# Second cross attention: weight low parts on VectorE, stack ones ahead of ScalarE's row, later context blocks through ScalarE's queue

### What does this kernel compute?

```python
def _L1_xattn_ref(query, key, value, mask, Wq, bq, Wk, bk, Wv, bv, Wo, bo):
    B, L, D, H = (4, 1024, 512, 16)
    DK = D // H
    ...
    q = proj(query, Wq, bq)
    k = proj(key, Wk, bk)
    v = proj(value, Wv, bv)
    scale = 1.0 / jnp.sqrt(jnp.asarray(DK, q.dtype))
    score = jnp.einsum('bhqd,bhkd->bhqk', q, k) * scale
    m = mask[:, None, :, :]
    score = jnp.where(m == 0, jnp.asarray(-1000000000.0, score.dtype), score)
    p = jax.nn.softmax(score, axis=-1)
    x = jnp.einsum('bhqk,bhkd->bhqd', p, v)
    ...
    return x @ Wo.T + bo

x = x + _L1_xattn_ref(_layernorm(x, axis=-1), ctx_1024, ctx_1024, mask_Bx1xS2_ik0, ...)
```

### Which lines change?

The low parts of the key and value weights are computed by VectorE, around the scaling of the query bias, and no longer by GpSimd. ScalarE writes the ones of stack slots 4 to 7 in one go before the row, and no longer one per step at steps 5 to 8. Context blocks 4 and later are loaded by DMAs issued from ScalarE's queue, block 4 at step 9 (was 5) and block `i + 5` at step `16 i + 13` (was `16 i + 10`), and no longer from SyncE's. Their split into high and low parts begins four steps later.

```diff
--- before.py
+++ after.py
@@ -2371,10 +2371,6 @@
                 u, s = divmod(n, NT)
                 if s == 10 and u + 1 < 4 * B:
                     queries(u + 1)
-                if n == 5:
-                    features(4)
-                if n % 16 == 10 and n // 16 + 5 < 4 * B:
-                    features(n // 16 + 5)
                 for j in range(4):
                     if n % 64 == (25, 25, 30, 34)[j] and n // 64 + 1 < B:
                         mask(4 * (n // 64 + 1) + j)
@@ -2401,9 +2397,6 @@
             pool.wait_ge(ones_ready, 1)
             for c in range(C):
                 low(0, c)
-            for k in range(2):
-                pool.wait_ge(w_hi_done, k + 1)
-                pool.tensor_tensor(w_lo[:, k], wst[:, k], w_hi[:, k], ALU.subtract).then_inc(w_lo_done, 1)
             for c in range(C):
                 low(1, c)
             for n in range(LAST):
@@ -2419,8 +2412,8 @@
                         pool.wait_ge(pv_mm, m - 2)
                     pool.tensor_tensor(p_lo[:, m % 3, :], p32[:, m % 2, :], p_hi[:, m % 3, :], ALU.subtract)\
                         .then_inc(plo_done, 1)
-                if n % 4 == 2 and n >= 8 and (n - 8) // 16 + 4 < 4 * B:
-                    low((n - 8) // 16 + 4, (n - 8) // 4 % 4)
+                if n % 4 == 2 and n >= 12 and (n - 12) // 16 + 4 < 4 * B:
+                    low((n - 12) // 16 + 4, (n - 12) // 4 % 4)
 
         @block.scalar
         def _(act):
@@ -2460,6 +2453,13 @@
                 act.activation(ks[3 * DH1:P, i].rearrange("p h (a n) -> p (h a) n", n=P),
                                onesb[3 * DH1:P, :].unsqueeze(1).to_broadcast([DH1, 16, P]), ACT.Copy)\
                    .then_inc(stack_ones, 1)
+
+            def features(n):
+                act.wait_ge(chi_done, C * (n - 1))
+                act.wait_ge(clo_done, C * (n - 1))
+                b, j = n // 4, n % 4
+                act.dma_start(cT[:, n % 2], t["ctxT"][b].rearrange("(c p) s -> p c s", p=P)[:, :, j * 512:(j + 1) * 512])\
+                   .then_inc(ct_in[n % 2], 16)
 
             norm.scalar(act)
             turn.scalar(act, ps, HT)
@@ -2477,10 +2477,14 @@
             for g in range(QUADS):
                 act.activation(q_hi[:, g, :], q32[:, g, :], ACT.Copy).then_inc(q_hi_done, 1)
             act.wait_ge(w_lo_done, 2)
+            for i in range(4, KR):
+                stack_slot_ones(i)
             act.wait_ge(q_lo_done, QUADS)
             for n in range(LAST):
-                if 5 <= n < 9:
-                    stack_slot_ones(n - 1)
+                if n == 9:
+                    features(4)
+                if n % 16 == 13 and n // 16 + 5 < 4 * B:
+                    features(n // 16 + 5)
                 m = n - C1LAG
                 if 0 <= m < N:
                     if m % 64 == 0:
@@ -2593,11 +2597,17 @@
                 dve.wait_ge(back_mm, b + 1)
                 dve.tensor_tensor(X[:, b, :], X[:, b, :], ps[:, bank_o(b), :], ALU.add).then_inc(res_done, 1)
 
+            def weights_low(k):
+                dve.wait_ge(w_hi_done, k + 1)
+                dve.tensor_tensor(w_lo[:, k], wst[:, k], w_hi[:, k], ALU.subtract).then_inc(w_lo_done, 1)
+
             norm.vector(dve, step, Hn, X)
             for c in range(C):
                 high(0, c)
+            weights_low(0)
             dve.wait_ge(bq_in, 16)
             dve.tensor_scalar(bqs[:], bq[:], DH1 ** -0.5, None, ALU.mult).then_inc(bq_ready, 1)
+            weights_low(1)
             dve.wait_ge(vec_in, 48)
             dve.tensor_scalar(kcol[:], mcol32[:], 0.0, None, ALU.not_equal).then_inc(kcol_ready, 1)
             dve.wait_ge(kcol_ready, 1)
@@ -2626,8 +2636,8 @@
                     key_low(G)
                 if n < 8:
                     high(2 + n // 4, n % 4)
-                if n % 4 == 1 and n >= 8 and (n - 8) // 16 + 4 < 4 * B:
-                    high((n - 8) // 16 + 4, (n - 8) // 4 % 4)
+                if n % 4 == 1 and n >= 12 and (n - 12) // 16 + 4 < 4 * B:
+                    high((n - 12) // 16 + 4, (n - 12) // 4 % 4)
                 if n % NT == 11 and 3 <= n // NT + 1 < 4 * B:
                     zero_row(n // NT + 1)
                 b, s = divmod(n, 4 * NT)
```

### What did one profiled run look like?

One profiled execution on the slowest core, in us unless ns is written; L12 is line 12 of the kernel. 1 busy time (PEld: TensorE's weight loads), 2 busy tenths in 40 slices (PEclk: granted clock), 3 DMA queues, 4 the chain that ended last, 5 costly groups with the idle time before them and its releaser, 6 DMA issues. The chain is left out here.

```text
span 2481.0 us, 57984 instructions
## 1 busy us (share of the span) xinstructions
PE 2265.0 (91%) x22147; PEld 1477.5 (60%) x22147; DVE 1838.4 (74%) x3392; ACT 1590.9 (64%) x2938; POOL 1135.0 (46%) x903
## 2 busy tenths in 40 slices
PE   6999999999999999998887799995789999998696
PEld 3456656665566656665454577772567677676452
DVE  6778878887888867777655799995777777767437
ACT  5556666666666666665363599983367777788523
POOL 3446676567666665545100000003367677656420
PEclk9999999999999999998899699997899999999797
DMA  6323432223322321124330799984544433333202
GB/s 209 104 56 91 127 92 63 68 85 108 93 71 73 106 76 40 43 61 156 111 128 26 247 360 363 363 320 145 163 125 122 132 117 121 99 92 126 88 1 87
DMA packets 247252, 313.59 MB, mean 126 GB/s; under 512 B 63152, under 2 KB 171568, under 8 KB 246080
## 3 DMA queue, kind: packets, MB, share of 16 engines
q1 hardware_dynamic: 243024, 301.75, 37.7%
q10 hardware_dynamic: 3312, 6.03, 0.6%
q0 software_dynamic: 640, 2.10, 0.3%
HBM read 226.23 MB, written 47.91 MB: 110 GB/s over the span
## 5 line engine op out<-in xcount | busy, mean ns | idle before, releaser
L587 POOL TENSOR_TENSOR a_late<-a_late 128x512 bf16<-128x512 f32 x272 | 316.1, 1162 | 357.7 <-ACT a_late L645 356.9
L986 PE MATMUL ps<-w,a_xhi 128*128 128x512 bf16 x1088 | 413.8, 380 | 5.5 <-POOL a_xlo L560 5.5
L987 PE MATMUL ps<-w,a_xhi 128*128 128x512 bf16 x1088 | 413.7, 380 | 0.0
L988 PE MATMUL ps<-w,a_xlo 128*128 128x512 bf16 x1088 | 413.5, 380 | 0.0
L2420 POOL TENSOR_TENSOR a_plo<-a_p,a_phi 128x512 bf16<-128x512 f32 x256 | 306.7, 1198 | 174.3 <-ACT a_phi L2457 165.3
L611 ACT ACTIVATE a_kraw<-ps 128x256 f32<-128x256 f32 x272 | 104.2, 383 | 368.7 <-PE ps L988 366.9
L2552 DVE CUSTOM_DVE_ANT_0 a_junk<-ps,a_biasrow 128x512 bf16<-128x512 f32 x256 | 176.1, 688 | 113.5 <-PE ps L2692 110.5
L2452 ACT ACTIVATE a_p<-ps,a_mcol 128x512 f32<-128x512 f32 x256 | 174.8, 683 | 83.0 <-PE ps L2710 75.3
L723 DVE TENSOR_TENSOR a_v<-ps,a_v 128x256 bf16<-128x256 f32 x272 | 114.4, 421 | 149.3 <-ACT a_v L613 147.6
L737 DVE SCALAR_TENSOR_TENSOR a_kraw<-a_kraw,a_rn 128x1024 f32<-128x1024 f32 (+1 forms) x80 | 154.2, 1928 | 73.3 <-POOL a_rn L544 73.3
L544 POOL TENSOR_TENSOR a_rn<-a_rn,a_power 128x16 f32<-128x16 f32 (+1 forms) x80 | 204.0, 2550 | 6.7
(11 more groups left out here) (496 smaller groups left out, 6977.0 us busy)
## 6 DMA issues: line engine op xcount, KB each, us to landing
e_wst<-in_L_ffn_W SPq DMA_DIRECT2D x46, 2048.0 KB, 10.3
a_ks<-a_khi SPq DMA_DIRECT2D x256, 64.0 KB, 2.0
a_ks<-a_klo SPq DMA_DIRECT2D x256, 64.0 KB, 2.0
a_ct<-in_ctxT SPq DMA_DIRECT2D x16, 1024.0 KB, 6.8
a_ks<-k1h_d SPq DMA_DIRECT2D x128, 128.0 KB, 2.5
xa<-in_ctx SPq DMA_DIRECT2D x8, 1024.0 KB, 6.0
a_xn<-in_ctx SPq DMA_DIRECT2D x8, 1024.0 KB, 5.8
k1h_d<-a_khi SPq DMA_DIRECT2D x64, 128.0 KB, 2.0
```

What stands on the lines that cost most here:

```text
L587: pool.tensor_tensor(p_lo[:, m % 3, :], p32[:, m % 2, :], p_hi[:, m % 3, :], ALU.subtract)\
L986: pe.matmul(out, x_hi[:, c, tile], w_hi[:, c, g, :], start=(c == 0), stop=False)
L987: pe.matmul(out, x_hi[:, c, tile], w_lo[:, c, g, :], start=False, stop=False)
L988: last = pe.matmul(out, x_lo[:, c, tile], w_hi[:, c, g, :], start=False, stop=(c == C - 1))
```

### How fast was the old version?

| | us |
|---|---|
| median of 3 runs | 2470.45 (2467.92 to 2483.75) |
| the profiled execution's own time | 2482.76 |
| its span, first to last instruction | 2481.0 |
| TensorE busy | 2265.0 (91%) |
| VectorE busy | 1838.4 (74%) |
| ScalarE busy | 1590.9 (64%) |
| GpSimd busy | 1135.0 (46%) |
| mean granted TensorE clock | 0.961 |

### Faster or slower?

The edit hardly moved the run time (-0.31%).

| | before | after |
|---|---|---|
| median of 22 runs each, us | 2473.1 (2464.0 to 2483.8) | 2466.88 (2460.8 to 2474.3) |
| ratio after to before | | 0.9969 (95% interval 0.9959 to 0.998) |
| span of the profiled execution, us | 2481.0 | 2467.6 |
| granted TensorE clock in it | 0.961 | 0.966 |

The change makes the kernel 0.31% faster, 7.7 us of 2473 by the ratio. Ratios are made of undisturbed executions alone: a few others took longer, up to 9311 us, at the two kernels timed last and at the kernel before beside them, and the ratios leave them out. The two profiled spans differ by more (13.4 us), but 5.7 us of that lie ahead of the stage that changed: its first TensorE instruction is at 1719.55 before and at 1713.81 after, and nothing ahead of it was touched. So times inside the stage are counted from that instruction here.

A forecast was written before the change was run, and what follows sets the result against it. The prediction took TensorE to bound the stage, busy almost throughout. From 2470.5 us it subtracted 3 us for the head and 4 us for key waits, giving 2463.5 us, range 2455 to 2472.

The forecast's parts named there:

- GpSimd's subtractions slow VectorE beside them: Head: beside GpSimd's 8.12 us, bias scaling takes 3.88 us and two mask reads 4.64; without it some 0.2 and 1.5.
- The first k32, the first block of keys that VectorE takes over, comes 3 us earlier: Head: VectorE nets about 3 us, so k32 comes about 3 us earlier and TensorE's 6.75 us stall shrinks by as much.
- The head wins 3 us net: Head of the stage: VectorE's earlier k32, less the ones' delay, plus the second pair's return, taken as 3 us net.
- The ones delay the first k_hi and give something back at the second value copy: ScalarE before the row: ones take 7.4 us to 1748.9, so k_hi starts as late as before; the second pair comes back.
- Leaving SyncE's queue gives 4 us of key waits back: Row: 1 MB loads no longer directly ahead of key stores; 4 us of TensorE's 11.9 us key waits come back.
- Moving the splits four steps later costs nothing: Row: starting the context blocks' high and low splits four steps later was expected to have no visible cost.
- TensorE stalls visibly only in the head: Whole stage: TensorE busy almost throughout, visible stalls only in the head, the longest there 6.75 us before the second key block.
- The way to the other side, late exponents and competing transfers: Row: load issues, each perhaps 1 us on ScalarE, delay exponents; 12 loads compete with key transfers; nothing won, 2479 us.

### Why was the prediction right in its time and partly wrong in its reasons?

The forecast was 7 us less, 2463.5 us in 2455 to 2472. The timed ratio of 0.9969 (0.9959 to 0.998) is 7.7 us less, with a median of 2466.9 us. The gain has two main causes of about the same size. One is that GpSimd's subtractions no longer run beside VectorE in the head: with the weights' low parts alone on VectorE the kernel was 4.4 us faster (ratio 0.9982, 0.9966 to 0.9999). The other is that the context loads start at a later step of the pipeline and meet the key stores less: with the loads and their splits alone changed the kernel was 4.4 us faster as well (0.9982, 0.9969 to 0.9995), with TensorE's key waits down from 11.9 to 8.5 us, and with only the steps changed, the loads still on SyncE's queue, 10.4 us (0.9958, 0.9941 to 0.9975). Writing the ones ahead of the row brought nothing: with them back in the row the changed kernel had the same ratio, 0.9969.

- **GpSimd's subtractions slow VectorE beside them: right.** In the kernel before, VectorE's 128x4 bias scaling took 3.88 us beside GpSimd's 8.12 us of low parts and two mask reads took 4.64 us; in the changed kernel 0.16 and 0.89 us. The low parts cost VectorE 2.70 + 2.29 us. The Trainium skill, page SBUF — State Buffer, section "SBUF: two separate sides", says that VectorE and GpSimd share a port pair which an instruction of one, where it needs it, holds for its whole length while the other is blocked; this case agrees: the 128x4 scaling took about as long as one of GpSimd's subtractions (4.08 us).
- **The first k32, the first block of keys that VectorE takes over, comes 3 us earlier: right.** It went from 29.4 to 26.2 us into the stage.
- **The head wins 3 us net: the term was sized too small.** The first row of maxima came 5.4 us earlier (73.3 to 67.9), with the low parts alone changed just as much. The sum counted stalls only and left out the clock behind them. After its 6.75 us stall TensorE ran 128x512 matmuls in 0.63 us, at 1.2 GHz, for 4 us; after the 1.05 us stall of the changed kernel they took 0.38 us, at 2.4 GHz. From 20 us into the stage to that row the granted clock rose from 0.87 to 0.96, and to 1.00 with the low parts alone. With these alone TensorE's waits in its first 75 us of the stage, apart from the first, fell by 3.1 us (13.2 to 10.1), so about 2.3 of the 5.4 us are left for the clock; this is a difference and not a measurement, since no run changed the clock alone.
- **The ones delay the first k_hi and give something back at the second value copy: the first half right, the second wrong.** The first k_hi started 30.3 us into the stage before and 31.1 us after, and TensorE got a new stall of 3.57 us, with 3.2 us of slow matmuls behind it. The second value copy came at 37.8 us instead of 40.6, but with the low parts alone changed, the ones still in front of it, at 37.3 us. The cost stayed hidden too: 2.2 us at the first maximum, 0.4 us at the first row.
- **Leaving SyncE's queue gives 4 us of key waits back: this is the step that failed.** In the changed kernel the key waits fell by 2.4 us (11.9 to 9.5), and what helped was the later step that came with the other queue. With only the steps changed and the loads still on SyncE's queue the kernel was 10.4 us faster, and the changed kernel with its loads put back on SyncE's queue had a ratio of 0.9935 (0.9918 to 0.9952), below that of the change. At step 10 of 16 the 1 MB load and the query loads stood ahead of the key stores, and the low key store then took 4.8 us in the median and up to 8 us, against 1.7 us over all blocks. At step 13 on SyncE the load follows the read back of the keys and the next low store is mostly 3 to 7 us away; TensorE's key waits in the stage fall from 11.9 to 3.7 us with the low parts moved and to 4.6 us without. At step 13 on ScalarE the load mostly starts 0.8 us ahead of a low key store, the store takes 5.0 us in the median, and the waits fall only to 9.5 us. The Trainium skill, page DMA: Bandwidth & Descriptors, section "Rules for kernel authors", says that DMAs of different issuing engines run on the same 16 engines and interleave, so that spreading them brings no bandwidth; this case agrees: the low key store took 5.0 us in the median beside a load in the other queue and 4.8 us beside one in its own.
- **Moving the splits four steps later costs nothing: nothing speaks against it.** They were not moved alone, but no view of TensorE's waits names a split of the row in any of the kernels, and the kernel with steps and splits alone moved was faster.
- **TensorE stalls visibly only in the head: not so.** In the kernel before it waited 9.0 us for keys past its first 75 us in the stage, up to 3.4 us at a time, and the second cause above lies there.
- **The way to the other side, late exponents and competing transfers: the second half is real.** An issue lasts 0.37 us in ScalarE's stream and not 1 us, but the transfers did compete. Beside the same steps on SyncE's queue this took about half of the gain and not all of it. With the loads two steps later in ScalarE's stream the key waits fell to 2.6 us and the waits for the exponents' low parts rose from 8.1 to 11.6 us, with no clear gain in time (ratio 0.9961 against 0.9969); whether the issue in ScalarE's stream causes these waits was not isolated.

That the time came out right is partly luck: the head was worth more than forecast, and the loads were worth about the 4 us of the forecast, but for another reason.

What stays open is how the two parts add up. In single profiled executions they bring 6.3 and 8.0 us at the last row of maxima, and together 7.8. The timed ratios, which are less precise than that difference, are compatible with plain addition.

### What carries over to other kernels?

In this kernel the large load did its harm less by the queue that it was in than by what was in flight when it started: put it where the short transfers that somebody waits for have just landed, and use the issuing engine's program order to get it there. When a change moves a transfer to another queue and to another step at once, try the step alone; here it brought 10.4 us and both together 4.4, with intervals that just touch, and on top of the low parts the step alone was clearly ahead (0.9935 against 0.9969). And look whether slow matmuls follow a TensorE stall before you price it, since shortening it may return them too.

### What did the runs show of the hardware?

- Low key store to read back (64 blocks, 128 KB each store) took 1.7 us in the median. With a 1 MB load started 0.8 us before it in the other queue it took 5.0 us in the median of 9 blocks (4.8 to 6.5), and with such a load, started 1.0 to 3.2 us before it, and small loads ahead of it in the same queue 4.8 us in the median of 12 (3.7 to 8.0). The second queue spared it the longest delays and not the delay.
- A 1 MB context load of the row landed after 5.4 us in the median from ScalarE's queue and after 6.1 us from SyncE's at the same steps, but after 5.6 us from SyncE's at the old steps: the queue alone does not set it.
- The length of a stall did not settle what followed it. Stalls of 6.75, 3.57, 2.64 and 2.44 us were followed by 4.0, 3.2, 3.1 and 3.1 us of TensorE at 1.2 GHz, one of 4.49 us in the kernel with the steps alone by 5.8 us; stalls of 3.10 and 3.04 us in the kernel with the low parts alone, and one of 1.05 us, by none. A stall of 3.10 us at the same place, in the changed kernel with the ones back in the row, was followed by 3.5 us of it.
